# A projection stage with its passes dealt out anew between ScalarE, VectorE and GpSimd

**Profile.** One profiled execution on the slowest core, in us unless ns is written; L12 is line 12 of the kernel. 1 busy time (PEld: TensorE's weight loads), 2 busy tenths in 40 slices (PEclk: granted clock), 3 DMA queues, 4 the chain that ended last, 5 costly groups with the idle time before them and its releaser, 6 DMA issues. The chain is left out here.

```text
span 7407.4 us, 182261 instructions
## 1 busy us (share of the span) xinstructions
PE 6379.0 (86%) x63676; PEld 2003.2 (27%) x63676; DVE 6313.0 (85%) x6287; ACT 6982.0 (94%) x5852; POOL 6128.7 (83%) x2958
## 2 busy tenths in 40 slices
PE   9658888888888888888888888888888888888886
PEld 4322222222222222222222222222222222222224
DVE  1768888888888888888888888888888888888886
ACT  1469999999999999999999999999999999999994
POOL 2348888888888888888888888888888888888883
PEclk9889999999999999999999999999999999999998
DMA  4531111111111111111111111111111111111113
GB/s 88 171 110 24 27 24 27 24 27 24 27 24 26 24 26 24 25 25 24 27 23 27 23 27 24 27 24 27 23 27 23 27 23 27 23 27 24 27 24 96
DMA packets 561489, 253.69 MB, mean 34 GB/s; under 512 B 404212, under 2 KB 518416, under 8 KB 560452
## 3 DMA queue, kind: packets, MB, share of 16 engines
q1 hardware_dynamic: 548292, 227.07, 16.1%
q0 software_dynamic: 12288, 14.67, 1.1%
HBM read 195.10 MB, written 61.10 MB: 35 GB/s over the span
## 5 line engine op out<-in xcount | busy, mean ns | idle before, releaser
L770 POOL TENSOR_TENSOR prob<-prob,weight 128x904 f32<-128x904 f32 x2816 | 5981.9, 2124 | 835.8 <-ACT prob L824 835.8
L802 DVE SCALAR_TENSOR_TENSOR prob<-adj_a,scores 128x904 f32<-128x904 bf16 x5632 | 5918.1, 1092 | 762.6 <-PE scores L852 751.0
L827 ACT ACTIVATE prob<-prob 128x1808 f32<-128x1808 f32 x2816 | 5913.4, 2100 | 3.3 <-DVE prob L802 3.3
L869 PE MATMUL sums<-prob,v_aug 128*9 128x339 f32 x45088 | 3743.3, 449 | 3.8 <-POOL prob L770 1.7
L824 ACT ACTIVATE prob<-scores 128x904 f32<-128x904 f32 x2816 | 3689.2, 1310 | 24.7 <-PE scores L852 24.7
L852 PE MATMUL scores<-q_st,k_st 50*128 50x452 bf16 x16896 | 2634.4, 359 | 817.2 <-ACT prob L824 785.0
L852 PEld LDWEIGHTS scores<-q_st,k_st 50*128 50x128 bf16 x16896 | 809.1, 92 | 3486.9 <-ACT prob L824 1646.4
L869 PEld LDWEIGHTS sums<-prob,v_aug 128*9 128x9 f32 x45088 | 962.3, 89 | 1555.6 <-issue 1552.6
L572 POOL TENSOR_TENSOR parts<-weight,parts 128x1024 bf16<-128x1024 f32 (+1 forms) x44 | 93.7, 2129 | 271.3 <-DVE parts L552 264.4
L190 PE MATMUL ps<-adj_a,part 128*128 128x452 bf16 x528 | 145.6, 357 | 13.9 <-DMA weight<-in_adjT_dram 11.5
L793 DVE COPY o_sb<-sums 128x339 f32<-128x339 f32 x257 | 131.2, 510 | 25.1 <-PE sums L869 4.4
(11 more groups left out here) (93 smaller groups left out, 736.6 us busy)
## 6 DMA issues: line engine op xcount, KB each, us to landing
k_st<-k_d SPq DMA_DIRECT2D x256, 126.9 KB
q_st<-q_d SPq DMA_DIRECT2D x1280, 21.2 KB
q_st<-q_d SPq DMA_DIRECT2D x1280, 21.1 KB
k_st<-k_d SPq DMA_DIRECT2D x256, 84.6 KB
k_d<-parts SPq DMA_DIRECT2D x10, 1536.0 KB
q_d<-parts SPq DMA_DIRECT2D x10, 1536.0 KB
o_d<-o_sb SPq DMA_DIRECT2D x903, 11.9 KB
z<-o_d SPq DMA_DIRECT2D x21, 576.0 KB, 5.5
```

What stands on the lines that cost most here:

```text
L770: nc.gpsimd.tensor_tensor(p, p, weight[:, half, pair].rearrange("p (j n) -> p j n", n=CH), ALU.mult).then_inc(weighed, 1)
L802: nc.vector.scalar_tensor_tensor(out=prob[:, buffer(s), :, cols], in0=adj_a[:, half, pair, :, cols], scalar=ADJ_GAIN, in1=S[:, 2 * u:2 * u ...
L827: nc.scalar.activation(p, p, ACT.Exp).then_inc(exps, 1)
L869: last = nc.tensor.matmul(O[32 * g:32 * g + H + 1, half, 0:QT], v_aug[:, par, t, :], prob[:, buffer(s), j, g * QT:(g + 1) * QT], start=(t ...
```

**Starting point.**

| | us |
|---|---|
| median of 3 runs (lowest to highest) | 7411.58 (7410.56 to 7416.06) |
| profiled execution, time | 7409.28 |
| profiled execution, span | 7407.4 |
| busy: TensorE, VectorE, ScalarE, GpSimd | 6379.0, 6313.0, 6982.0, 6128.7 |
| one pass of a full tile, high cast (L519, ScalarE) | 1.045 |
| square (L522, ScalarE) | 1.045 |
| value copy (L527, ScalarE) | 1.022 |
| remainder (L544, VectorE) | 1.220 |
| sum of squares (L549, VectorE) | 1.928 |
| middle cast (L552, VectorE) | 0.682 |
| k maximum (L555, VectorE) | 0.276 |
| low part (L572, GpSimd) | 2.131 |

**Computes.**

```python
# layer 0
x1 = swish((adj @ x) @ W + b)
x2 = swish((adj @ x1) @ W + b)
x = layernorm(x + x2)
# layer 1
q = (x @ Wq.T).reshape(d, n, h)        # d = 128, n = 2708, h = 8
k = (x @ Wk.T).reshape(d, n, h)
v = (x @ Wv.T).reshape(d, n, h)
a = einsum('dnh,dmh->dnm', q, k) * d**-0.5 + adj + adj
a = softmax(a, axis=2)
out = einsum('dnm,dmh->dnh', a, v).reshape(n, h * d) @ Wo.T
x = layernorm(x + out)
```

**Modification.** ScalarE makes the middle part of job i-1 behind the square of job i. VectorE adds the upper 512 squares to the lower 512, GpSimd adds 256 to 256 and 128 to 128, behind its low part. VectorE keeps a running maximum of 128 columns for k instead of one number per tile, and `ksq` has two buffers. VectorE copies the values out of PSUM.

```diff
--- before.py
+++ after.py
@@ -403,8 +403,8 @@
         v_sb = spare(4 * CW, 2, CW)
         bound = spare(6 * CW, T, D)
         guard = keep["spare"][:, 0:T * D].bitcast(BF16).rearrange("p (a t c) -> p a t c", a=2, c=D)
-        ksq = sb("ksq", [128, D])
-        kmax = sb("kmax", [128, T])
+        ksq = sb("ksq", [128, 2, D])
+        kmax = sb("kmax", [128, D])
         kall = sb("kall", [128, 2])
         ps = ctx.enter_context(nc.psum_tensor("ps1", [128, 8, 512], F32))
 
@@ -416,6 +416,8 @@
         remd = sem("remd")
         mid = sem("mid")
         low = sem("low")
+        halved = sem("halved_p")
+        quartered = sem("quartered")
         nsqd = sem("nsqd")
         maxd = sem("maxd")
         allmax = sem("allmax")
@@ -511,6 +513,10 @@
 
         @block.scalar
         def _(act):
+            def middle(i):
+                act.wait_ge(remd, i + 1)
+                nc.scalar.copy(buffer(i)[:, 8:16], by_row(rem[0:rows(i % T), i % 2])).then_inc(mid, 1)
+
             for i, (c, t) in enumerate(jobs):
                 sc = SCALE if c == "q" else 1.0
                 act.wait_ge(proj, i + 1)
@@ -520,21 +526,24 @@
                 if i >= 2:
                     act.wait_ge(nsqd, i - 1)
                 nc.scalar.activation(sq[0:rows(t), i % 2], bank(i), ACT.Square, scale=sc).then_inc(sqd, 1)
-                if c == "q":
-                    act.wait_ge(projv, t + 1)
-                    if t >= 2:
-                        act.wait_ge(v_out[t % 2], v_out_by(t - 2))
-                    nc.scalar.copy(v_sb[0:rows(t), t % 2],
-                                   ps[0:rows(t), 4 + 2 * (t % 2):6 + 2 * (t % 2), :].rearrange("p a b -> p (a b)")).then_inc(v_cp, 1)
+                if i >= 1:
+                    middle(i - 1)
+            middle(len(jobs) - 1)
             act.wait_ge(allmax, 1)
             act.wait_ge(nsqd, len(jobs))
             nc.scalar.activation(bound, bound, ACT.Sqrt, scale=kall[:, 1:2]).then_inc(rooted, 1)
 
         @block.vector
         def _(dve):
+            def longest(t):
+
+                dve.wait_ge(nsqd, t + 1)
+                dve.wait_ge(maxd, t + 1)
+                r = rows(t)
+                nc.vector.tensor_tensor(kmax[0:r], kmax[0:r], ksq[0:r, t % 2], ALU.max).then_inc(maxd, 1)
+
             nc.vector.memset(bound[:, FULL], 0.0)
             nc.vector.memset(kmax[:], 0.0).then_inc(maxd, 1)
-            dve.wait_ge(maxd, 1)
             for i, (c, t) in enumerate(jobs):
                 sc = SCALE if c == "q" else 1.0
                 r = rows(t)
@@ -543,19 +552,19 @@
                     dve.wait_ge(low, i - 1)
                 nc.vector.scalar_tensor_tensor(out=by_row(rem[0:r, i % 2]), in0=by_row(bank(i)), scalar=sc,
                                                in1=buffer(i)[:, 0:8], op0=ALU.mult, op1=ALU.subtract).then_inc(remd, 1)
-                if c == "k" and t >= 1:
-                    dve.wait_ge(maxd, t + 1)
-                lengths = ksq[0:r] if c == "k" else bound[0:r, t]
-                nc.vector.tensor_reduce(lengths, sq[0:r, i % 2].rearrange("p (h c) -> p c h", h=H),
-                                        AX.X, ALU.add).then_inc(nsqd, 1)
-                dve.wait_ge(remd, i + 1)
-                nc.vector.tensor_copy(buffer(i)[:, 8:16], by_row(rem[0:r, i % 2])).then_inc(mid, 1)
-                if c == "k":
-                    dve.wait_ge(nsqd, i + 1)
-                    nc.vector.tensor_reduce(kmax[0:r, t:t + 1], ksq[0:r], AX.X, ALU.max).then_inc(maxd, 1)
-                    if t == T - 1:
-                        dve.wait_ge(maxd, T + 1)
-                        nc.vector.tensor_reduce(kall[:, 0:1], kmax[:], AX.X, ALU.max).then_inc(maxd, 1)
+                nc.vector.tensor_tensor(sq[0:r, i % 2, 0:512], sq[0:r, i % 2, 0:512], sq[0:r, i % 2, 512:1024],
+                                        ALU.add).then_inc(halved, 1)
+                if 1 <= i <= T:
+                    longest(i - 1)
+                if i == T:
+                    dve.wait_ge(maxd, T + 1)
+                    nc.vector.tensor_reduce(kall[:, 0:1], kmax[:], AX.X, ALU.max).then_inc(maxd, 1)
+                if c == "q":
+                    dve.wait_ge(projv, t + 1)
+                    if t >= 2:
+                        dve.wait_ge(v_out[t % 2], v_out_by(t - 2))
+                    nc.vector.tensor_copy(v_sb[0:r, t % 2],
+                                          ps[0:r, 4 + 2 * (t % 2):6 + 2 * (t % 2), :].rearrange("p a b -> p (a b)")).then_inc(v_cp, 1)
 
             dve.wait_ge(rooted, 1)
             nc.vector.tensor_scalar(bound, bound, -1.0, -ADJ_GAIN, ALU.mult, ALU.add).then_inc(guard_steps, 1)
@@ -567,10 +576,20 @@
 
         @block.gpsimd
         def _(pool):
+            pool.wait_ge(maxd, 1)
             for i, (c, t) in enumerate(jobs):
+                r = rows(t)
+                squares = sq[0:r, i % 2]
                 pool.wait_ge(mid, i + 1)
-                nc.gpsimd.tensor_tensor(buffer(i)[:, 16:24], by_row(rem[0:rows(t), i % 2]), buffer(i)[:, 8:16],
+                nc.gpsimd.tensor_tensor(buffer(i)[:, 16:24], by_row(rem[0:r, i % 2]), buffer(i)[:, 8:16],
                                         ALU.subtract).then_inc(low, 1)
+                pool.wait_ge(halved, i + 1)
+                nc.gpsimd.tensor_tensor(squares[:, 0:256], squares[:, 0:256], squares[:, 256:512], ALU.add).then_inc(quartered, 1)
+                pool.wait_ge(quartered, i + 1)
+                if c == "k" and t >= 2:
+                    pool.wait_ge(maxd, t)
+                lengths = ksq[0:r, t % 2] if c == "k" else bound[0:r, t]
+                nc.gpsimd.tensor_tensor(lengths, squares[:, 0:128], squares[:, 128:256], ALU.add).then_inc(nsqd, 1)
                 if i == T + 1:
                     pool.wait_ge(maxd, T + 2)
                     nc.gpsimd.partition_all_reduce(kall[:, 1:2], kall[:, 0:1], 128, bass.bass_isa.ReduceOp.max).then_inc(allmax, 1)
```

**After the run.** The kernel now needs 0.72% more time.

The changed kernel took 7466.04 us (median of 4 runs, 7464.65 to 7466.9), against 7411.7 us for the kernel before beside it. The ratio is 1.0072 with a 95% interval of 1.0056 to 1.0088: slower by 54 us. The profiled execution has a span of 7465.1 us, 57.7 us more than that of before.

What follows compares the result with a forecast made beforehand. The prediction took a serial loop over three engines, plus a store wait, to bound the projection stage: k half +26 us, q half +12 us, tail about even, given as together +37 us, 7448 us, range 7428 to 7466.

Steps and rivals of the forecast that it cites:

- The lengths loop: Projection stage: square i waits for GpSimd's lengths of job i-2, a serial loop over three engines, about 5.3 us a tile.
- The quarter add: GpSimd's add of 256 to 256 squares behind its subtraction, about 0.55 us if its time scales with elements.
- the eighth add: GpSimd's add of 128 to 128 squares, about 0.3 us if its time scales with elements.
- the hand-overs: Four or five passings of work between engines in each tile's loop, 0.3 to 0.4 us together.
- Square, cast and subtraction: The loop's other passes: square issued to the next in about 0.92 us, cast about 1.03, subtraction 2.13.
- a wait for the store: Even tiles' high cast waits for a store landing 6.1 us behind the subtraction: 0.6 us a pair more, 5.6 a tile.
- two halves, +26 and +12 us: Projection stage: k half 22 x (5.6 - 4.43) = +26 us, q half 22 x (5.5 - 4.94) = +12 us.
- only alternate pairs waited for a store: K half before: alternate pairs wait for the store of two pairs back, VectorE sets the pace between; 4.43 us a tile.
- The tail: End of the stage: about even, since the last lengths end about as late as the last value copy did.
- VectorE's work: Projection stage: losing the sum, cast and k maximum takes VectorE from about 4.1 to below 3 us a tile.
- The value copy: Projection stage: it moves to VectorE, which has room for it; no time was added.
- The bytes stored: Projection stage: the DMA volume stays the same; no time was added.

**Why the forecast direction and mechanism were right, and its size too small.**

**The main cause.** The change made the kernel 54 us slower (7466.04 against 7411.7 us), where the forecast was 37 us slower, 7448 us, with a range up to 7466: right in direction and at the very end of its range. It is slower because ScalarE issues the middle cast of a job (one tile of k or q) only behind the square of the next one, and behind that job's wait for a store. That place closes loops over ScalarE, GpSimd and the stores, which hold a tile at 5.85 us where it took 4.43 us in the k half and 4.94 us in the q half. With that cast alone moved to the head of the next job, and every pass on its new engine, the stage fell from 268.7 to 202.4 us (212.4 us before the change) and the kernel to 0.9984 of the time before (0.9975 to 0.9994). So the place of the cast cost about 66 us. This includes the blocking between VectorE and GpSimd that comes with it and is priced below: taken away alone, it gave back 9.8 us.

**The lengths loop.** The prediction said that the next square waits for the lengths (the sums of the squares over the heads), that GpSimd makes these behind its subtraction, that the subtraction waits for a cast that stands behind a square, and that this loop sets the pace. This is what the trace of after shows: square to square 5.85 us, with ScalarE idle ahead of the square for GpSimd (2.97 us at odd tiles, 0.4 at even ones) and GpSimd idle ahead of its subtraction for ScalarE (2.07 us). Its length was put at 5.3 us; that is the term that was mis-sized. The quarter add was taken at 0.55 us and took 1.17, the eighth add at 0.3 and took 0.45, together 0.77 us more; the hand-overs, taken at 0.3 to 0.4 us, came to some 0.15, since a pass is issued before the end of the one ahead of it. Square, cast and subtraction were right.

**Why the quarter add was long.** Most of what the adds took more, 0.46 of 0.77 us, is blocking between the two engines. VectorE's add of two SBUF operands starts while GpSimd's subtraction runs and ends about 0.55 us after it, 2.5 us in all; GpSimd's quarter add takes 0.46 us longer beside that end than it does alone. With VectorE's add moved to where GpSimd is idle, the two took 0.68 and 0.72 us. The Trainium skill, in "SBUF — State Buffer", section "Who interferes with whom", says that a VectorE instruction with two SBUF inputs contends with a GpSimd instruction that reads SBUF, and that the later one waits for all of the earlier. By that rule the two take turns, and the traces agree: 2.51 us beside GpSimd, 0.68 us alone. What is left of the miss is that GpSimd's time doesn't scale down with the elements: 2.12 us for 1024 columns, 0.72 for 256 and 0.45 for 128 (a quarter and an eighth of 2.12 are 0.53 and 0.27).

**The store loop.** The prediction added a wait for the store, 0.6 us a pair of tiles, on top of the lengths loop. That step was wrong. The store is not added, it is a loop of its own: landing, high cast, square, middle cast of the tile before, subtraction, next store, landing, 11.2 us a pair or 5.6 us a tile. In the changed kernel it hides just under the lengths loop of 5.85. It was shown by opening the other: with the sum of squares put back on VectorE, the pair took 11.22 us and the kernel still stood at 1.0043 of the time before; with the cast between the high cast and the square it took 10.28 us. So a shorter chain of adds brings little: with the blocking gone, the pair took 11.21 us and the stage 258.9 us.

**What the errors did to the sum.** The prediction's two halves, +26 and +12 us, make 38 and not 37; that changes nothing. In the k half the loop was put 0.55 us too short and 0.3 us a tile too much was added for the store, so the 5.6 us a tile came near the 5.85 by luck. The first two tiles also came only 1.8 us apart, so that 22 tiles took 124.3 us and not 22 x 5.85 = 128.7. So the k half went from 96.3 to 124.3 us, +28 where +26 was forecast. In the q half the forecast was +12 us, from 5.5 us a tile, a number between the 5.3 of the loop and the 5.6 of the k half that the prediction does not work out; it was +28.3. Of the 16 us missed, about 8 are the pace: 22 x (5.85 - 5.5). The rest is GpSimd's stand and the two ends of the half. The prediction also read the rows of before as if only alternate pairs waited for a store; they show waits of 5.76 and 3.74 us ahead of two pairs in a row. Its sum starts from the measured 17.72 us and isn't touched by this.

**The term that was not in the sum.** GpSimd stands about 13 us around its one reduction over the partitions, 6.03 and 6.99 us of issue about 0.38 us of work after the change, 5.61 and 6.91 us before it. After the change it lay on the loop and cost 10.7 us, as the kernel without it showed; before, the waits for stores hid part of it, and the same edit won 6.9 us. The difference, 3.8 us, is the change's.

**The tail.** The prediction called it even. Without the reduction in either kernel it is 5.0 us from the last square to the root before the change and 9.2 us after, since the last lengths now stand behind GpSimd's last subtraction: 4.2 us more. (With the reduction it is 7.4 and 9.2 us; the kernel before then happens to wait 5.5 us for a store ahead of its last value copy.) At the start of the q half the first square waits another 0.5 us for lengths. Pace 7.7, stand 3.8, tail 4.2 and start 0.5 us make up the 16 us.

**What was off the path.** The prediction took VectorE's work to fall from 4.1 to below 3 us a tile. In the k half of the changed kernel it stays at 4.0 us (remainder 1.23, blocked add 2.51, maximum 0.29), and the loop would hide a fall in any case. With the cast moved to the head it is 2.5 us a tile, and the stage is 10 us shorter than before the change. No run shows how much of these 10 us each of the moved passes gives. The value copy on VectorE had room: the q half, which has it, runs at the same 5.85 us a tile as the k half, which doesn't. The bytes stored are the same. Attention was nearly unchanged, since 56.2 of the 57.7 us between the spans lie in the stage.

**What to carry to other kernels.**

When a pass moves to another engine, write down where in that engine's queue it stands and what stands ahead of it: here a cast placed behind the next square, and behind a wait for a store, cost 66 us, of which the two passes that had grown explain 10. Add up every closed loop through that place and take the longest, not their sum; a second loop just below the first (5.6 beside 5.85 us) leaves little to gain from mending the first alone. Price an add of two SBUF operands on VectorE beside such work on GpSimd as if the two took turns.

**What the runs showed of the hardware that was not expected.**

- VectorE's fp32 add of 128 x 512 out of SBUF took 0.68 us with GpSimd idle, and 2.51 us when it started 0.16 us into GpSimd's subtraction, ending with its own length behind it. Started 0.74 us into the subtraction it took 1.93 us. VectorE's reduction of one SBUF operand is not touched: with the sum put back it took 1.96 us beside GpSimd's subtraction, and before the change 1.92.
- With the middle cast between high cast and square even a 128-column maximum on VectorE, 0.28 us alone, took 2.20 us beside the subtraction.
- GpSimd's reduction over the partitions is 0.38 us in the profile and 13.4 us of GpSimd's time (12.9 before the change). The 6 us ahead of it and the 7 us behind it each begin with MODIFY_POOL_CONFIG instructions in GpSimd's queue (359.8 and 366.3 us), which are absent from this place in both kernels without the reduction. What fills the microseconds that follow them, no run here shows.
